# First layer's attention set-up: queries and keys read from SBUF by the heads, row-position results in buffers of their own, and their products behind the key products

### What is the reference?

```python
N, C, heads, hd = 1024, 384, 12, 32            # 32 x 32 positions
# layer 0: attention with relative positions, on group-normed x
qkv = x @ qkv_w.T + qkv_b
attn  = einsum('bqd,bkd->bqk', q * hd**-0.5, k)
rel_h = einsum('bhwc,hkc->bhwk', q, rel_pos_h[idx])
rel_w = einsum('bhwc,wkc->bhwk', q, rel_pos_w[idx])
attn  = softmax(attn + rel_h[..., :, None] + rel_w[..., None, :])
x = x + (attn @ v) @ proj_w.T + proj_b
# layer 1: plain attention on layer-normed tokens, residual
# then 8 experts, top 2 of each token, relu between w1 and w2, residual
```

### What was edited?

The first layer makes the three query units first, then the three key units, in four pairs of PSUM banks instead of two; the second layer keeps its order. The first layer's position products follow directly, where two of the eight value tiles stood ahead of them. Their high parts go to `r_hi`, which lies over the exponentials' buffer `prob`, and their low parts to `r_lo`, one half of which lies over `t` (the residual input). So `parts` keeps queries and keys, and every head copies them from there within SBUF; the stores of queries and keys to DRAM are gone. The position results are stored in twelve transfers of all 128 partitions, those of the second table behind the two `load_m`. The first two heads take their `qm` rows from `r_hi`. The load of `t` is issued behind the first two heads' operands, and GpSimd adds the bias to it after its work for the last head. ScalarE waits for all position stores ahead of the first exponential.

```diff
@@ -37,10 +37,11 @@
-EARLY = (2, 0)
-BETWEEN = (([], [], [], [], [], [], [(0, 0), (0, 1)], [(0, 2), (0, 3), (0, 4), (0, 5), (0, 6), (0, 7), (1, 0), (1, 1), (1, 2), (1, 3), (1, 4)]),
+UNITS = (((0, 0), (1, 0), (2, 0), (0, 1), (1, 1), (2, 1)), ((0, 0), (0, 1), (1, 0), (1, 1), (2, 0), (2, 1)))
+UNIT_BANK = ((0, 2, 4, 6, 0, 2), (0, 2, 0, 2, 0, 2))
+VALUE_BANK = (5, 4)
+BETWEEN = (([], [(0, 0), (0, 1)], [(0, 2), (0, 3)], [(0, 4), (0, 5)], [(0, 6), (0, 7)], [(1, 0)], [(1, 1), (1, 2)], [(1, 3), (1, 4)]),
            ([(0, 0), (0, 1)], [(0, 2)], [(0, 3), (0, 4)], [(0, 5)], [(0, 6), (0, 7)], [(1, 0)], [(1, 1), (1, 2)], [(1, 3), (1, 4)]))
@@ -55,7 +56,7 @@
-SLOTS = ("Q_LO", "Q_HI", "RH_HI", "RW_HI", "RH_LO", "RW_LO", "K_HI", "K_LO")
+SLOTS = ("RH_HI", "RW_HI", "RH_LO", "RW_LO")
 PART = {"Q_LO": 0, "Q_HI": 1, "K_HI": 2, "K_LO": 3}
...
@@ -114,7 +114,10 @@
-        first_start = -(-nc.sbuf_base // 32) * 32
+        put, t_end = placed(-(-nc.sbuf_base // 32) * 32)
+        r_lo0 = nc.alloc_sbuf_tensor_at("r_lo0", [P, KT, N], F32R, offset=t_end[0])
+        t = put("t", [P, TT, C])
+        first_start = t_end[0]
         put, first_end = placed(first_start)
@@ -133,20 +136,22 @@
         km = [put(f"km{i}", [96, N], F32R) for i in range(2)]
+        k_full = nc.alloc_sbuf_tensor_at("k_full", [P, 2, N], F32, offset=att_end[0])
         qb = [put(f"qb{i}", [P, N], F32R) for i in range(2)]
         va = [put(f"va{i}", [P, TT, HD]) for i in range(2)]
+        r_hi = nc.alloc_sbuf_tensor_at("r_hi", [P, 2, KT, N], F32R, offset=att_end[0])
         prob = put("prob", [P, NP, N])
         qf = put("qf", [P, KT, N])
-        osb = [put(f"osb{i}", [P, QUARTER]) for i in range(2)]
         vsb = put("vsb", [P, 2, QUARTER])
-        rec = put("rec", [P, QUARTER])
         bd = vsb[:].rearrange("p a b -> p (a b)")[:, 0:2 * REL * 4].rearrange("p (w i g) -> p w i g", w=2, g=4)
         mcol = put("mcol", [P, 2, TT], F32R)
-        kf = prob[:, 0:2, :]
-        ebf = prob[:, 3, :]
+        late_put, late_end = placed(att_end[0])
+        eb_full = nc.alloc_sbuf_tensor_at("eb_full", [P, N], F32, offset=att_end[0])
+        r_lo = [r_lo0, late_put("r_lo1", [P, KT, N], F32R)]
+        rec = put("rec", [P, QUARTER])
+        osb = [put(f"osb{i}", [P, QUARTER]) for i in range(2)]
         grp = qf[:].rearrange("p a b -> p (a b)")[:, 0:KT * KT * P].rearrange("p (g c) -> p g c", c=P)
...
@@ -345,7 +352,7 @@
             sp.dma_start(bqk[:], a["bqk"]).then_inc(ld_bq, 16)
-            for dst, name in ((ebf, "eb"), (ident[:], "ident"), (before[:], "before")):
+            for dst, name in ((eb_full[:], "eb"), (ident[:], "ident"), (before[:], "before")):
                 sp.dma_start(dst, a[name]).then_inc(ld_c, 16)
@@ -354,7 +361,6 @@
             sp.dma_start(gate[:], a["gate"].rearrange("(k p) e -> p k e", p=P)).then_inc(ld_c, 16)
-            sp.dma_start(t[:], a["x"].rearrange("(t p) c -> p t c", p=P)).then_inc(ld_t, 16)
             sp.wait_ge(eb_ok, 1)
@@ -363,13 +369,6 @@
-                def store_qk(m):
-                    sp.wait_ge(split[0], 4 * m + 4)
-                    for g in range(4):
-                        for at, name in ((0, "Q_LO"), (2, "K_HI")):
-                            sp.dma_start(D[4 * m + g, slot[name]:slot[name] + 2].rearrange("s d n -> d s n"),
-                                         f(parts[g * HD:(g + 1) * HD, m, at:at + 2, :])).then_inc(st_q[min(m, 1)], 16)
                 def rows(h, name, n=1):
@@ -383,29 +382,26 @@
                     sp.sem_inc(m_free, 1)
-                    if L == 0:
-                        sp.dma_start(f(qm[b][:]), rows(h, "Q_HI", 3)).then_inc(ld_m[L][b], 16)
-                        sp.dma_start(f(km[b][0:HD, :]), rows(h, "K_HI")).then_inc(ld_m[L][b], 16)
-                    else:
-                        at = at or (h % 4, h // 4)
-                        sp.dma_start(f(qm[b][0:HD, :]), held(at, "Q_HI")).then_inc(ld_m[L][b], 16)
-                        sp.dma_start(f(km[b][0:HD, :]), held(at, "K_HI")).then_inc(ld_m[L][b], 16)
+                    at = at or (h % 4, h // 4)
+                    sp.dma_start(f(qm[b][0:HD, :]), held(at, "Q_HI")).then_inc(ld_m[L][b], 16)
+                    sp.dma_start(f(km[b][0:HD, :]), held(at, "K_HI")).then_inc(ld_m[L][b], 16)
+                    if L == 0 and isinstance(h, int) and h < 2:
+                        for w in range(2):
+                            sp.dma_start(f(qm[b][(w + 1) * HD:(w + 2) * HD, :]),
+                                         f(r_hi[at[0]:P:4, w, at[1], :])).then_inc(ld_m[L][b], 16)
+                    elif L == 0:
+                        sp.dma_start(f(qm[b][HD:3 * HD, :]), rows(h, "RH_HI", 2)).then_inc(ld_m[L][b], 16)
                     sp.sem_inc(a_free, 1)
+                    at = at or (h % 4, h // 4)
+                    for i, (query, key) in enumerate((("Q_LO", "K_HI"), ("Q_HI", "K_HI"), ("Q_HI", "K_LO"))):
+                        sp.dma_start(f(qa[b][i * HD:(i + 1) * HD, :]), held(at, query)).then_inc(ld_a[L][b], 16)
+                        sp.dma_start(f(ka[b][i * HD:(i + 1) * HD, :]), held(at, key)).then_inc(ld_a[L][b], 16)
                     if L == 0:
-                        sp.dma_start(f(qa[b][0:2 * HD, :]), rows(h, "Q_LO", 2)).then_inc(ld_a[L][b], 16)
-                        sp.dma_start(f(qa[b][2 * HD:3 * HD, :]), rows(h, "Q_HI")).then_inc(ld_a[L][b], 16)
-                        sp.dma_start(f(ka[b][0:HD, :]), rows(h, "K_HI")).then_inc(ld_a[L][b], 16)
-                        sp.dma_start(f(ka[b][HD:3 * HD, :]), rows(h, "K_HI", 2)).then_inc(ld_a[L][b], 16)
                         sp.dma_start(f(qb[b][:]), rows(h, "RH_HI", 4)).then_inc(ld_a[L][b], 16)
-                    else:
-                        at = at or (h % 4, h // 4)
-                        for i, (query, key) in enumerate((("Q_LO", "K_HI"), ("Q_HI", "K_HI"), ("Q_HI", "K_LO"))):
-                            sp.dma_start(f(qa[b][i * HD:(i + 1) * HD, :]), held(at, query)).then_inc(ld_a[L][b], 16)
-                            sp.dma_start(f(ka[b][i * HD:(i + 1) * HD, :]), held(at, key)).then_inc(ld_a[L][b], 16)
@@ -425,41 +421,32 @@
-                def first_heads():
+                if L == 0:
+                    def store_rel(w):
+                        for m in range(KT):
+                            for name, src in ((("RH_HI", "RW_HI")[w], r_hi[:, w, m, :]), (("RH_LO", "RW_LO")[w], r_lo[w][:, m, :])):
+                                sp.dma_start(D[4 * m:4 * m + 4, slot[name]].rearrange("a d n -> d a n"),
+                                             f(src)).then_inc(st_r, 16)
+                    sp.wait_ge(rel_ev, 8)
+                    store_rel(0)
+                    sp.wait_ge(rel_ev, 16)
+                    sp.wait_ge(split[0], 8)
+                    load_m(0, 0)
+                    load_m(1, 1)
+                    store_rel(1)
+                    sp.wait_ge(split[0], 4 * KT)
+                    sp.wait_ge(st_r, 16 * 4 * KT)
+                    load_a(0, 0)
+                    load_a(1, 1)
+                    sp.dma_start(t[:], a["x"].rearrange("(t p) c -> p t c", p=P)).then_inc(ld_t, 16)
+                else:
+                    sp.wait_ge(pv_ok[0], TT * NH)
+                    sp.wait_ge(split[1], 4)
                     load_m(0, 0)
                     load_a(1, 1)
-                if L == 0:
-                    for m in range(KT):
-                        store_qk(m)
-                else:
-                    sp.wait_ge(pv_ok[0], TT * NH)
-                    sp.wait_ge(split[1], 4)
-                    first_heads()
-                if L == 0:
-                    def store_rel(h, w=None):
-                        names, part = (slice(0, 4), slice(0, 4)) if w is None else (slice(w, 4, 2), slice(w, 4, 2))
-                        sp.dma_start(D[h, slot["RH_HI"]:slot["RH_HI"] + 4][names].rearrange("s d n -> d s n"),
-                                     f(parts[h % 4:P:4, h // 4, part])).then_inc(st_r[min(h // 2, 1)], 16)
-                    sp.wait_ge(rel_ev, 8)
-                    for h in range(4):
-                        store_rel(h, 0)
-                    sp.wait_ge(rel_ev, 16)
-                    for h in range(2):
-                        store_rel(h, 1)
-                    sp.wait_ge(st_q[0], 16 * 8)
-                    sp.wait_ge(st_r[0], 16 * 4)
-                    first_heads()
-                    for h in range(2, 4):
-                        store_rel(h, 1)
-                    for h in range(4, NH):
-                        store_rel(h)
-                    sp.wait_ge(st_r[1], 16 * NH)
-                    sp.wait_ge(st_q[1], 16 * 16)
                 load_row(0, 0)
@@ -566,10 +553,11 @@
-                if L == 0:
-                    pool.wait_ge(ld_c, 16 * 16)
-                    pool.wait_ge(ld_t, 16)
-                else:
+                def add_bias():
```

(91 more changed lines are left out.)

### What does the profiler show before the change?

One profiled execution on the slowest core, in us unless ns is written; L12 is line 12 of the kernel. 1 busy time (PEld: TensorE's weight loads), 2 busy tenths in 40 slices (PEclk: granted clock), 3 DMA queues, 4 the chain that ended last, 5 costly groups with the idle time before them and its releaser, 6 DMA issues. The chain is left out here.

```text
span 977.2 us, 18043 instructions
## 1 busy us (share of the span) xinstructions
PE 906.1 (93%) x6139; PEld 693.5 (71%) x6140; DVE 497.7 (51%) x858; ACT 325.9 (33%) x561; POOL 457.6 (47%) x359
## 2 busy tenths in 40 slices
PE   4969699999999999999999998978999999999991
PEld 3448377767676544666666645648999999999991
DVE  5323757767674354777787825603243333344234
ACT  0112045454454322355455461302232232232230
POOL 0200057867678320076676760184266366366303
PEclk9989789999999999999999998898999999999996
DMA  8473854334342003055657425631554544554314
GB/s 287 101 172 104 305 160 117 104 106 136 87 136 61 17 1 87 11 145 152 193 154 213 123 49 200 213 137 33 200 175 150 202 173 149 203 173 147 93 31 142
DMA packets 75904, 132.95 MB, mean 136 GB/s; under 512 B 14264, under 2 KB 52152, under 8 KB 75856
## 3 DMA queue, kind: packets, MB, share of 16 engines
q1 hardware_dynamic: 64688, 114.33, 38.6%
q10 hardware_dynamic: 9120, 11.74, 3.5%
q0 software_dynamic: 2048, 6.29, 2.0%
HBM read 78.81 MB, written 37.26 MB: 119 GB/s over the span
## 5 line engine op out<-in xcount | busy, mean ns | idle before, releaser
L951 DVE TENSOR_REDUCE mhalf<-ps 128x1 f32<-128x512 f32 x384 | 243.7, 682 | 102.2 <-PE ps L660 98.3
L1132 ACT ACTIVATE prob<-ps 128x1024 f32<-128x1024 f32 x192 | 190.3, 1026 | 210.3 <-PE ps L681 97.0
L548 POOL TENSOR_TENSOR qf<-qf,prob 128x1024 f32<-128x1024 f32 x79 | 188.3, 2383 | 16.2 <-POOL qf L548 8.0
L855 PE MATMUL ps<-xT,w 128*128 128x128 f32 x1440 | 165.9, 277 | 1.4 <-ACT xT L1188 1.4
L855 PEld LDWEIGHTS ps<-xT,w 128*128 128x128 f32 x1440 | 165.1, 194 | 2.2 <-issue 2.1
L671 PE MATMUL ps<-qa,ka 97*128 97x512 f32 x384 | 147.2, 426 | 6.2 <-DMA qa<-row 5.0
L660 PE MATMUL ps<-km,qm 96*128 96x512 f32 x384 | 144.5, 458 | 6.1 <-DVE mhalf L951 5.0
L1208 ACT ACTIVATE h_f<-ps,b1c 128x128 f32<-128x128 f32 x240 | 68.4, 368 | 216.1 <-PE ps L855 161.4
L660 PEld LDWEIGHTS ps<-km,qm 96*128 96x128 f32 x384 | 112.8, 321 | 30.8 <-DVE mhalf L951 15.4
L1076 DVE CAST h_hi<-h_f 128x512 fp32r<-128x512 f32 x60 | 38.0, 634 | 138.3 <-ACT h_f L1208 138.0
L681 PE MATMUL ps<-prob,va 128*32 128x256 f32 x1536 | 107.5, 385 | 0.0
(11 more groups left out here) (132 smaller groups left out, 932.2 us busy)
## 6 DMA issues: line engine op xcount, KB each, us to landing
w<-in_w SPq DMA_DIRECT2D x24, 768.0 KB, 11.8
w_raw<-in_w SPq DMA_DIRECT2D x24, 768.0 KB, 7.5
heads<-parts SPq DMA_DIRECT2D x32, 256.0 KB, 4.6
qb<-heads SPq DMA_DIRECT2D x12, 512.0 KB, 4.5
xs<-zero SPq DMA_DIRECT2D x8, 768.0 KB, 3.7
qm<-heads SPq DMA_DIRECT2D x12, 384.0 KB, 3.5
qa<-parts SPq DMA_DIRECT2D x36, 128.0 KB, 2.4
ka<-parts SPq DMA_DIRECT2D x36, 128.0 KB, 2.4
```

Of the source, the lines that this page charges most:

```text
L548: pool.tensor_tensor(acc[b], acc[b], prob[:, n % NP, :], ALU.add).then_inc(a_ok[L], 1)
L855: last = mm(ps[:, g, c % HG * P:(c % HG + 1) * P], w1[b][:, k, c * P:(c + 1) * P], xT[:, k, :], start=(k == 0), stop=(k == KT - 1))
L951: v.tensor_reduce(mhalf[:, b, qt, half:half + 1], ps[:, MAX_BANK[i], :], AX.X, ALU.max).then_inc(mx_ok[L], 1)
L1132: act.activation(prob[:, s % NP, :], ps[:, 3 + 2 * (s % 2):5 + 2 * (s % 2), :].rearrange("p a b -> p (a b)"), ACT.Exp).then_inc(p_ok[L], 1)
```

### What were the times without the change?

| | |
|---|---|
| median of 3 runs | 976.9 us (974.95 to 977.31) |
| the profiled execution: its time | 979.0 us |
| the profiled execution: its span | 977.2 us |
| mean granted TensorE clock of the span | 0.966 |
| TensorE busy | 906.1 us (93%) |
| VectorE busy | 497.7 us (51%) |
| GpSimd busy | 457.6 us (47%) |
| ScalarE busy | 325.9 us (33%) |

### What did the forecast say?

The prediction bounded the first layer's set-up by a transfer chain ending with the row: first score near 112 us instead of 125, 13 us less, with heads, second layer and experts unchanged, giving 964 us, range 957 to 972.

### What happened to the run time?

Change in run time: -0.64%.

The changed kernel took 971.1 us (968.4 to 972.0, 4 runs) against 977.1 us (974.95 to 978.5, 4 runs) before: a ratio of 0.9936, 95% interval 0.9909 to 0.9963. So it is faster, by 6 us, not by the 13 us that were forecast. Run a second time, beside one of the experiments, the changed kernel took 967.4 us (965.9 to 972.0, 7 runs) against 978.8 us: a ratio of 0.9896, interval 0.9869 to 0.9924. So the total's gain is 6 us in one comparison and some 11 us in the other, and the two intervals overlap.

What follows compares the result with a forecast made beforehand.

Steps and rivals of the forecast that it cites:

- the 13 us that were forecast: First layer's set-up: first score near 112 us instead of near 125 us, a gain that should reach the end.
- The gain ahead of the maxima: Position products: start near 57 us, 128 take about 20.5 us, end near 77 us, 11 us sooner.
- The failed step: From `qm` near 83 us: VectorE needs some 22 us for maxima and values, ready near 105 us.
- The chain of transfers: Before the first score: position stores, heads' operands, then the row, behind `t` (4 to 7 us), landing near 112 us.
- The feared way to a slower kernel: Position stores at 199 GB/s, not 421, score no sooner, ten copies per head delaying heads: 982 us; chance of slower 0.06.
- the bias add behind the last head: End of the first layer's heads: the late bias add should fit beside the last head; no size given.

### Why it came out faster, and by less than was forecast

**Main cause.** The first layer's set-up reaches the first score 6.3 us sooner (116.9 us against 123.2 us), and the span is 7.0 us shorter. Two effects make this up. The position products end 13.6 us sooner, at 74.6 us instead of 88.2 us: 8.2 us because their evictions no longer wait for the queries and keys to be stored, 3.3 us because they no longer run at the low clock that followed this wait (0.50 from 68 to 72 us), and 2.1 us because they start sooner, two value tiles (3.9 us) having moved behind them. Of the 13.6 us, 7.3 us are given back behind the products, and the largest part of this is the new order there: the change also spread the first maxima over seven value tiles, where TensorE and VectorE wait for each other. With the maxima put back behind the values, this stretch took 36.8 us instead of 42.3 us, so 5.5 us hang on the placement, and the first score came at 110.7 us.

**The gain ahead of the maxima was right in kind, and a little small.** The forecast had the products start near 57 us, end near 77 us and so be 11 us sooner. They started at 56.8 us and ended at 74.6 us. The forecast took all 128 of them at the pace of 50 in 8 us, 20.5 us; they took 18.0 us, for 38 of them ran in the 4 us from 60 to 64 us. It is the missing wait and not the missing traffic: with the 6.3 MB of stores put back, into a buffer that nobody reads, the kernel took 971.4 us, and from the products' end to the first score it took 42.2 us, as the changed kernel did with 42.3 us.

**The failed step is the time from the landing of `qm` to the first score.** The forecast added up VectorE's work, 26 maxima of 0.68 us and the value evictions, had VectorE ready 22 us after `qm` landed, and let the row and then the first score follow at 112 us. But the first score came 35.7 us after `qm`, from 81.2 to 116.9 us. A busy sum is a bound only if the engine is never made to wait, and here the change set the order of two engines: a value tile's last products stood behind maxima products, which waited for banks that VectorE freed only behind the eviction of the tile before. VectorE stood idle for 13.1 us over six tiles. The first score stood in TensorE's order behind all of this, although the maxima of its own head were complete at 105.8 us. Two other kernels show that the alternation is the loss. With all 13 query tiles of maxima in one block, `qm`'s wait (2.5 us) and an even lower clock (0.53 and 0.50 from 80 to 96 us) notwithstanding, the first score started at 112.0 us, where the unaltered kernel beside it had 115.6 us. With the maxima behind the values, nearly as before the change, it started at 110.7 us, for 966.5 us in all: 0.9882 of the time before, interval 0.9839 to 0.9924, which is the gain that had been forecast. (The total alone would not show this, since a second comparison of the unaltered kernel gave 0.9896; the first score does.) `qm` came at 81.2 us where 83 us were forecast, so this was not the transfers.

**A smaller part was the starting point.** The forecast's 13 us are 125 less 112 us. The first score before the change was at 123.2 us, so 1.8 us of the 6.7 us that are missing at the first score were never there to be gained; the other 4.9 us are the later first score, 116.9 us instead of 112 us.

**What the low clock and the wait for `qm` cost.** TensorE waited 3.8 us for `qm` at the second value tile, and the granted clock of 80 to 88 us was 0.79, of 92 to 96 us 0.57. The same turn, four maxima and a value tile, left VectorE idle for 3.37 us with the clock low and 2.01 us with it whole; with two such turns that is some 2.7 us, a part of the 13.1 us. A kernel that began the maxima at the fourth value tile lost the wait and some of the turns together and had its first score at 109.5 us (964.6 us), so how the rest divides between the wait and the turns is not settled.

**The chain of transfers did not set the first score.** The forecast let the row set it, near 112 us. In the changed kernel the row's load was issued at 108.4 us and TensorE did not wait for it. But the chain stood close behind: with the maxima behind the values TensorE waited 2.2 us for the row, whose store was issued behind the 1.5 MB load of `t`. With `t` loaded behind the first rows as well, the first score started at 107.2 us, 3.5 us sooner, and the kernel took 961.5 us. So the load of `t` ahead of the row was a cost that the changed kernel could not show, since another wait ended later.

**The feared way to a slower kernel did not come.** It supposed position stores at 199 GB/s. From 68 to 72 us the new transfers of all 128 partitions moved 397 GB/s. The heads did not visibly suffer from ten copies each instead of seven: from the first score on the kernel took 853.3 us against 854.0 us, and 848.7 us in a second execution. That is as fine as one can tell, for the bias add behind the last head too.

### What carries over to other kernels?

When two engines share a stretch through a few banks, do not forecast it by the busier engine's sum: write down both orders and follow one round, from one eviction to the next, for each engine may stand behind the other. Interleaving pays only if the filler does not stand between the producer and the work that frees its buffer; here running the two jobs one after the other brought the next stage 3.6 us sooner. When a wait on a store goes, ask whether it was the bytes or the buffer that was waited for: here the buffer, so the same stores ran beside the products at no cost that could be measured.

### What did the runs show of the hardware that had not been expected?

The rate of a store from SBUF went by which partitions it read, not by how many. These are the totals of the first kernel's DMA traffic from 45 to 60 us (queries and keys, 32 neighbouring partitions in a transfer) and from 106 to 118 us (position results, every fourth partition, 32 in a transfer), and of the changed kernel from 66 to 74 us (all 128 partitions):

```profile
DMA packets 921, 3.02 MB, mean 202 GB/s; under 512 B 183, under 2 KB 183, under 8 KB 921
```

```profile
DMA packets 1383, 4.96 MB, mean 413 GB/s; under 512 B 172, under 2 KB 172, under 8 KB 1383
```

```profile
DMA packets 805, 2.99 MB, mean 373 GB/s; under 512 B 79, under 2 KB 79, under 8 KB 804
```

The share of time in which the DMA engines were busy is 0.92 or more in all three. The size of a transfer is not what differs: the first kernel's 256 KB stores of every fourth partition moved 263 GB/s from 80 to 84 us with the DMA engines busy for only 0.68 of the time, those of neighbouring partitions, as large, 202 GB/s at 0.92. The Trainium skill, page "SBUF — State Buffer", section "Door 1: The DMA port swizzle", says that partitions 0 to 31 reach only half of the 16 ports and all 128 reach all of them, with limits of about 218 and 436 GB/s; the traces agree with 202 GB/s for the neighbouring partitions and up to 397 GB/s (from 68 to 72 us) for all 128. Every fourth partition, 413 GB/s here, is on all 16 ports by that section's table of ports. The position stores were thus no slower per byte in the kernel before.
